# Issuing the projection two heads ahead, and the copy of y one head later, in a selective-scan loop

### What is the reference?

```python
x_proj = jnp.einsum('bld,ed->ble', x, W_xproj)       # x: 8 x 2048 x 2048
dt = jax.nn.softplus(x_proj[..., :Dm])
B_ssm = x_proj[..., Dm:Dm + N]                       # N = 16
C_ssm = x_proj[..., Dm + N:]
A = -jnp.exp(A_log)

def step(h, inp):
    x_t, dt_t, B_t, C_t = inp
    A_bar = jnp.exp(dt_t[..., None] * A)
    B_bar = dt_t[..., None] * B_t[:, None, :]
    h = A_bar * h + B_bar * x_t[..., None]
    y_t = jnp.einsum('bdn,bn->bd', h, C_t) + D * x_t
    return (h, y_t)
```

### What does the change do?

The projections of heads 0 and 1 are issued ahead of the loop. Inside it, the projection of head dh+2 (its weight load, matmuls, Exp and Ln) is issued after the scans of head dh and before its transposes. The copy of y of head dh-1 out of PSUM is issued after the scans of head dh, ahead of that Exp; the last head's copy follows the loop. The instructions themselves, their buffers and what they wait for are as they were.

```diff
--- before.py
+++ after.py
@@ -538,9 +538,20 @@
                 out=dstb[:, n * TC:(n + 1) * TC], in_=bank[:, 0:TC],
                 func=AF.Copy), waits=wv, tag=f"bcv{c}_{k}")
 
+        def emit_yev(dhy):
+            bank = pb[4 + (dhy % 2)]
+            for tt in range(NTT):
+                S.comp("act", lambda e, dhy=dhy, tt=tt, bank=bank: e.activation(
+                    out=ybf[:, tt * D + dhy * 128:tt * D + (dhy + 1) * 128],
+                    in_=bank[:, tt * 128:(tt + 1) * 128], func=AF.Copy),
+                    waits=[f"ytp{c}_{dhy}"] +
+                          opt(f"r1af{c-1}_{tt}" if dhy == 0 else "~"),
+                    tag=f"yev{c}_{dhy}_{tt}")
+
+        emit_xpj(0, 1)
+        emit_xpj(1, 2)
         for dh in range(ND):
             hb0 = 0
-            emit_xpj(dh, dh + 1)
             S.comp("dve", lambda e, dh=dh: e.tensor_mul(
                 dxt[:, dh * TC:(dh + 1) * TC],
                 dtb[:, dh * TC:(dh + 1) * TC],
@@ -574,6 +585,10 @@
                     data1=aub[:, (4 + slot) * TC:(5 + slot) * TC],
                     initial=hst[:, g:g + 1], op0=ALU.mult, op1=ALU.add),
                     waits=sw, tag=f"scan{c}_g{g}")
+            if dh >= 1:
+                emit_yev(dh - 1)
+            if dh + 2 < ND:
+                emit_xpj(dh + 2, dh + 3)
             hc = S.comp("dve", lambda e, dh=dh, hb0=hb0: e.tensor_copy(
                 hst[:, dh * NST:(dh + 1) * NST],
                 hbf[:, hb0 + TC - 1:hb0 + NST * TC:TC]),
@@ -615,12 +630,7 @@
                       (opt(f"yev{c}_{dh-2}_{NTT-1}") if dh >= 2 else
                        opt(f"xevq{c}_{14+dh}")),
                 n=NST * NTT + NTT, tag=f"ytp{c}_{dh}")
-            for tt in range(NTT):
-                S.comp("act", lambda e, dh=dh, tt=tt, bank=bank: e.activation(
-                    out=ybf[:, tt * D + dh * 128:tt * D + (dh + 1) * 128],
-                    in_=bank[:, tt * 128:(tt + 1) * 128], func=AF.Copy),
-                    waits=[yt] + opt(f"r1af{c-1}_{tt}" if dh == 0 else "~"),
-                    tag=f"yev{c}_{dh}_{tt}")
+        emit_yev(ND - 1)
 
         for tt in range(NTT):
             tb = c * NTT + tt
```

### What does the profiler show before the change?

How to read it: one execution, slowest core, us unless ns; L and a number is a source line. 1 busy time by engine, 2 the same in 40 slices (tenths; PEclk the granted TensorE clock), 3 DMA queues, 4 the chain that set the end, 5 groups by cost and what they waited for, 6 DMA issues and landing times.

```text
span 11692.2 us, 85244 instructions; the slowest of 8 cores (11651.8 to 11692.2 us)
## 1 busy us (share of the span) xinstructions
PE 5002.5 (43%) x21976; PEld 2972.3 (25%) x21976; DVE 5462.3 (47%) x7236; ACT 2562.4 (22%) x6860; POOL 1959.7 (17%) x2469
## 2 busy tenths in 40 slices
PE   2023334334333343434334333314999722278880
PEld 1011112323322232323223233201333311133330
DVE  1034544665556556565665656676444465500003
ACT  1543443222222122222222222211111122200000
POOL 0000000332323223232332323300111000000000
PEclk5555555666666666666666666656999855589995
DMA  6854442001010100101001010011222222254455
GB/s 214 277 203 160 173 172 100 26 26 47 26 47 26 43 29 29 41 28 43 29 26 44 28 43 29 22 47 59 86 86 85 77 98 104 104 170 159 158 166 167
DMA packets 131095, 1022.92 MB, mean 87 GB/s; under 512 B 16386, under 2 KB 16642, under 8 KB 45442
## 3 DMA queue, kind: packets, MB, share of 16 engines
q1 hardware_dynamic: 91060, 781.51, 19.7%
q0 software_dynamic: 39568, 235.96, 5.0%
HBM read 781.47 MB, written 235.93 MB: 87 GB/s over the span
## 4 chain that ended last, share of the span: by engine, by line
PE 39%; DVE 26%; issue 12%; DMA 11%; ACT 9%; POOL 1%; SPq 1%; DVEq 1%; ACTq 0%; POOLq 0%
PE pb L492 8%; PE pb L787 8%; PE pb L961 8%; DVE hcb L583 7%; DVE hbf L571 7%; PE pb L603 6%; ACT aub L553 3%; DMA wsl<-w 3%; PE pb L793 2%; DMA gr<-g_s 2%; PE pb L525 2%; PE pbf L343 1%; ACT stg L396 1%; DVE xq2b L910 1%; DVE mb L904 1%
## 5 line engine op out<-in xcount | busy, mean ns | idle before, releaser
L603 PE MATMUL pb<-identT,hcb 128*128 128x128 f32 x4096 | 746.3, 361 | 3394.9 <-DVE dxx L591 3368.3
L571 DVE TENSOR_TENSOR_SCAN hbf<-aub,hst 128x256 f32<-128x256 f32 x2048 | 1728.3, 883 | 109.0 <-DVE aub L561 3.2
L603 PEld LDWEIGHTS pb<-identT,hcb 128*128 128x128 f32 x4096 | 701.2, 195 | 3442.6 <-issue 3442.6
L561 POOL TENSOR_TENSOR aub<-dxt,bbf 128x256 f32<-128x256 f32 x1024 | 838.9, 824 | 3308.9 <-DVE dxt L544 1789.7
L553 ACT ACTIVATE aub<-dtb,anegT 128x256 f32<-128x256 f32 x2048 | 997.5, 505 | 836.9 <-DVE hbf L571 729.7
L544 DVE TENSOR_TENSOR dxt<-dtb,xlt 128x256 f32<-128x256 f32 x128 | 54.4, 425 | 2087.2 <-ACT dtb L507 2087.2
L492 PE MATMUL pb<-xlt,wxt 128*128 128x256 f32 (+1 forms) x4352 | 996.8, 389 | 5.4 <-DVE xlt L468 5.4
L961 PE MATMUL pb<-wq2s,xq2r 128*128 128x512 bf16 x4096 | 904.0, 382 | 176.8 <-DMA xq2r<-xq2t_s 176.8
L583 POOL TENSOR_TENSOR hcb<-hbf,cbf 128x256 f32<-128x256 f32 x1024 | 895.7, 907 | 447.9 <-DVE hst L577 447.9
L787 PE MATMUL pb<-wq1s,xq1t 128*128 128x512 bf16 x4096 | 930.5, 381 | 0.0
L492 PEld LDWEIGHTS pb<-xlt,wxt 128*128 128x128 f32 (+1 forms) x4352 | 814.4, 190 | 153.6 <-issue 33.3
(11 more groups left out here) (142 smaller groups left out, 5494.0 us busy)
## 6 DMA issues: line engine op xcount, KB each, us to landing
wxt<-wxpt_s SPq DMA_DIRECT2D x136, 1024.0 KB, 4.8
wsl<-w SPq DMA_DIRECT2D x128, 1024.0 KB, 5.5
wsl<-w SPq DMA_DIRECT2D x64, 2048.0 KB, 9.1
xq2r<-xq2t_s SPq DMA_DIRECT2D x64, 2048.0 KB, 10.4
g_s<-gb POOLq DMA_DIRECT2D x256, 256.0 KB, 2.3
gr<-g_s SPq DMA_DIRECT2D x64, 1024.0 KB, 4.9
wq1t_s<-stg POOLq DMA_DIRECT2D x16, 2048.0 KB, 7.7
wq2t_s<-stg POOLq DMA_DIRECT2D x16, 2048.0 KB, 6.8
```

What stands on the lines that cost most here:

```text
L561: ut = S.comp(eng_u, lambda e, dh=dh, n=n, slot=slot: e.tensor_mul(aub[:, (4 + slot) * TC:(5 + slot) * TC], dxt[:, dh * TC:(dh + 1) * TC], ...
L571: e.tensor_tensor_scan(out=hbf[:, hb0 + n * TC:hb0 + (n + 1) * TC], data0=aub[:, slot * TC:(slot + 1) * TC], data1=aub[:, (4 + slot) * TC: ...
L603: e.matmul(bank[:, tt * 128:(tt + 1) * 128], hcb[:, n * TC + tt * 128: n * TC + (tt + 1) * 128], ident[:, :], start=(n == 0), stop=False, ...
```

### How long did it take before?

| what | value |
|---|---|
| time, median of 3 runs | 11676.85 us |
| the profiled execution's own time | 11693.95 us |
| its span, slowest core (8 cores: 11651.8 to 11692.2) | 11692.2 us |
| VectorE (DVE) busy | 5462.3 us, 47% |
| TensorE (PE) busy | 5002.5 us, 43% |
| ScalarE (ACT) busy | 2562.4 us, 22% |
| GpSimd (POOL) busy | 1959.7 us, 17% |
| scans, L571 (DVE), 2048 of them | 1728.3 us, 883 ns each |
| projections, L492 (PE), 4352 matmuls | 996.8 us, 389 ns each |

### What was expected?

The prediction took VectorE to bound the state-space stage at 25.15 us per head, idle about 14.1 us before each further head. From 11677 us it took 1665 and added 65 for chunk starts: 10077 us, range 9985 to 10240.

### What happened to the run time?

The edit saved 14.0% of the run time.

The changed kernel took 10036.09 us (median of 8 runs, 10023.46 to 10073.89), beside 11681.69 us for the kernel before in the same series. The ratio is 0.8595, with a 95% interval from 0.8583 to 0.8608, so the change took away 1645.6 us. A ninth run of the changed kernel is on record at 10133.37 us and is not in this median; with it the median would be 10036.44 us. The prediction was 10077 us, within 9985 to 10240 us, and the measured time lies inside.

The account below looks back on a forecast made before the run.

Parts of the forecast that it names:

- VectorE sets the end of the stage, with 25.15 us per head: State-space stage: VectorE's scans, products and copies for one head run 25.15 us almost without a gap, setting the end.
- About 14.0 us go at each of 120 transitions, of which I take 1665 us: Between heads: about 14.0 of 14.1 us of VectorE's wait for dtb go, about 1680 us, taken as 1665.
- The 15 us taken off for stretching by a busy TensorE and ScalarE: Scan stage: saving lowered from about 1680 to 1665 us because VectorE now always runs beside busy TensorE and ScalarE.
- Eight chunk starts give back about 65 us: Chunk starts: head 0's exponentials wait for a second projection, 7.07 to 9.34 us, say 8; about 65 us over eight chunks.
- The strongest rival: TensorE's early projection: a buffer or bank frees only after the transposes, 14.1 us waits stay, 11742 us; slower given 0.02.
- the nearer rival: Scan stage: VectorE's instructions stretch 5% under the overlap, 120 x 1.3 = 150 us, about 10230 us; no separate chance given.

### Why was the prediction right?

The main cause of the 1645.6 us is the order in the queues of TensorE and ScalarE, taken together. (A head is a block of 128 channels; each of the eight chunks of 256 tokens has 16 of them. dxt is VectorE's product of dt and x that opens a head, dxx its last one.) Before, the projection of a head stood behind the previous head's transposes on TensorE, and VectorE sat idle for 14 us at each of 120 transitions between heads until dt was there. The kernel before has at such a transition

```profile
4003.75 0.27 PE L609 MATMUL pb<-identT,dxx 128*128 128x128 f32 x1
```

and starts its projection at 4003.86 us; the changed kernel also starts a projection 0.11 us after the last transpose, but it is that of a later head, and the next head's dt is already there. After, VectorE's wait for dt fell from 2087.2 us to 384.2 us, and those 384.2 us are the eight chunk starts.

The part of the change that does it was isolated. With only the copy of y moved, the kernel took 11684.8 us against 11682.6 us before, no difference. With only the projection moved, two heads ahead and in front of the transposes, it took 10695.4 us, about 60% of the gain. With both, 10036.1 us. The copy is worth nothing as long as the projection is late, and 659 us once it is not: ScalarE, working in order, otherwise waits at the copy for the end of the transposes, and the next head's exponentials stand behind it. The Trainium skill says the same of the queues ("PSUM — Partial Sum Buffer", section "Engine vs sequencer instructions"): ScalarE, VectorE and GpSimd take their instructions strictly first in, first out, and matmuls start in program order. The traces agree: the first scan of a head stood idle for 6.46 us in the kernel with only the projection moved, although the dt of its head had been there for the dxt product before it.

The distance of two heads is not what makes the gain. Queued one head ahead, in front of the transposes, the projection gave 9971.8 us, better than the change. Queued two heads ahead but behind the transposes, it gave only 11431.5 us, although TensorE then takes its matmuls in the same order as with one head ahead. What differs between these two is where ScalarE takes the Exp and Ln of the projection: behind the next head's exponentials, or in front of them. In every slow kernel something in front of the next head's exponentials in ScalarE's queue waits for TensorE's work at the transition: the Exp of that head's own projection, the copy of y, or the Exp of a later head.

Point by point against the prediction:

- "VectorE sets the end of the stage, with 25.15 us per head" held: in the changed kernel consecutive heads follow at 25.1 us (two dxx products start at 3571.36 and 3596.46 us), and between them VectorE waits for no other engine in the trace.
- "About 14.0 us go at each of 120 transitions, of which I take 1665 us" had the right mechanism and was a little small. From the kernel with one head ahead, which pays nothing at the chunk starts, the term is 5581.8 - 3868.8 = 1713 us, or 14.3 us each. The 15 us taken off for stretching by a busy TensorE and ScalarE were not there: scans 882 ns against 883. And the wait itself was 14.2 us and not 14.0: (2087.2 - 382.8) / 120, since the wait for dt at a chunk start is 48.0 us on average (384.2 / 8) and not 49.2. What is left, 0.1 us, is no more than the cores of one execution differ by (5567.6 to 5581.8 us for the stage before).
- "Eight chunk starts give back about 65 us" also had the right mechanism, and its size was off: it is 46 to 50 us, about 6 each and not 8. The second Exp came 6.90 us after the first, the scan stood idle for 6.35 us, and a little was made up, because GpSimd's first products were ready by then: the first two scans took 1.39 us and not 2.10.
- The net of the stage is thus 1713 - 50 = 1663 us, where 1600 were predicted. The median gain of 1645.6 us lies between; the runs of the changed kernel scatter over 50 us.
- The strongest rival, a buffer or bank that holds the early projection back until the transposes are done, did not show. The projection does follow a head's transposes, at 0.11 us, but by its place in the queue and early enough: started at 3577.57 us, it has its Exp at 3586.54 and its dxt product at 3622.27 us, 45 us later. A stretch of VectorE's instructions by 5%, the nearer rival (1.26 us a head, 151 us), did not show either.

### What carries over to other kernels?

When one engine is the limit and idles once in every iteration, write down for its late input what stands in front of it in each producer's queue. Neither a copy that waits for the end of an iteration nor an activation whose matmul is not yet done may stand in front of the next iteration's first activations. Move the whole chain of producers together, and only as far ahead as the slack asks: one iteration was enough here, and the second cost about 6 us at every start of the pipeline. A part that gains nothing when tried alone can be worth hundreds of microseconds beside another.

### What did the runs show of the hardware?

A scan of VectorE takes longer while GpSimd works on its products. In the kernel with the projection ahead and the copy in its old place, GpSimd had its first two products done before the first scan, and two scans took 1.39 us, 0.70 each; in the changed kernel, where they run beside two products of GpSimd, the first two take 2.10 us:

```profile
3572.65 2.04 POOL L572 TENSOR_TENSOR aub<-dxt,bbf 128x256 f32<-128x256 f32 x2 [0.63 <-DVE dxt L555]
3573.14 2.10 DVE L582 TENSOR_TENSOR_SCAN hbf<-aub,hst 128x256 f32<-128x256 f32 x2
```

In that trace of the changed kernel 1041 of the 2048 scans overlap no product of GpSimd and take 716 to 753 ns; 753 overlap one for 0.48 or 0.49 us and take 1024 to 1042 ns. The slowing is mutual: the two products of GpSimd took 2.04 us beside the scans and 1.66 us where the scans came late. Over the stage the mean of a scan fell from 882 to 840 ns with the copy in its old place, so about 84 of the 818.0 - 51.1 = 767 us that scans waited longer came back as shorter scans. The Trainium skill ("SBUF — State Buffer", section "SBUF: two separate sides") names a port pair that the two engines share, which an operation of VectorE with two inputs in SBUF holds against a GpSimd operation that reads SBUF. The rows agree that such a pair slows down; whether it is a lock held for a whole instruction, as that section says, they do not tell.
